# Delta layer on one Trainium2 core: keys projected ahead of the first cross product, sums of squares ahead of the substitution

## The chip, the cores and the metric

One core of a Trainium2 chip runs the whole program. The metric is the device time of one execution in microseconds. The kernel before was run three times: 3184.81 us is the median (3183.59 to 3190.29).

## The reference

Four layers follow one another on a sequence of 4 x 1024 tokens with 256 values each, every one with a layer norm ahead and a residual behind: a delta layer, an expert layer, an attention layer, an expert layer. Only the first is touched. With keys scaled to length 1, it is

```python
K = K / jnp.maximum(jnp.linalg.norm(K, axis=-1, keepdims=True), EPS)
def step(W, inp):
    q_t, k_t, v_t, b_t = inp
    pred = jnp.einsum('bhij,bhj->bhi', W, k_t)
    err = v_t - pred
    W_new = W + b_t[..., None, None] * jnp.einsum('bhi,bhj->bhij', err, k_t)
    o_t = jnp.einsum('bhij,bhj->bhi', W_new, q_t)
    return (W_new, o_t)
```

for 16 heads of 64 values, with `b_t` the sigmoid of a projection of the tokens, and a projection of the answers at the end.

## The kernel before

**Blocks.** The scan over tokens is cut into chunks of 64 tokens. A block is one chunk of two of the four sequences (128 rows on the partitions), so the layer has NB = 32 blocks. Within a chunk the recurrence is a triangular system: its Gram matrix of keys is built, the inverse of the triangular matrix is found, and the rest are matrix products. The inverse is found in two steps. The 16 x 16 blocks on the diagonal are inverted by a forward substitution on VectorE, and larger blocks follow from them with cross products on TensorE.

**Stages and lags.** Each engine has one list of (stage, lag) in the order of its program; `steps` (line 201) goes over s, and in step s runs every stage on block s - lag. Engines meet by semaphores only, so each engine's queue is in the order of its list. In step s the keys and queries of block s are made (lag 0), the Gram matrix and the substitution are those of block s - 1 (lag 1), and the inverse, the answers and the new state are those of block s - 2 (lag 2). The list of TensorE is at line 648, of VectorE at 508, of ScalarE at 395, of SyncE at 295, of POOL at 334.

**From one substitution to the next.** VectorE scales the Gram matrix by the rates (`gram`, L442, tile G). SyncE stores G in HBM (`blocks_out`, L262) and loads its diagonal blocks, one on each partition (`blocks_in`, L268, tile blk). VectorE waits for them (line 454) and runs 15 steps of the substitution, a multiplication (L458) and a sum (L462) each, cut into six pieces with other stages between them. `turn` (L468) copies the result. SyncE stores it (`inverses_out`, L273) and loads it twice in other layouts (`inverses_in`, L281 and L285). POOL expands both (L314 to T16, L320 to TT16), then masks the next G for two levels (`levels`, L304 twice). TensorE's `cross` (L576, recorded at L521, tile chain) waits for T16, VectorE's `keep_x` (L473) reads it, TensorE's `inverse` and ScalarE's `keep_inverse` (L377) follow. SyncE's list also has the store of the results (L293) and the loads of tokens (L230, `tokens` and `residual_rows`), two DMAs each.

**The keys.** TensorE's `keys` (L544) projects block s into banks c_ps; ahead of it, the Gram product of block s - 1, which shares these banks, must have been read by VectorE's `gram` and `causal`. ScalarE's `squares` (L355) reads the banks, VectorE's `sum_squares` sums them (L425) and clamps the sum from below (L427), ScalarE's `norms` (L360) takes the root, VectorE's `keys` takes the reciprocal (L431) and scales (L434, tile K), and TensorE's `turn_keys` (L559) transposes the result. ScalarE's list has `squares`, `keep_rest`, `keep_inverse`, `norms` in this order. After `turn_keys` TensorE has `turn_x` (the next tokens, after VectorE's `normalise`, L411) and `second`, for which VectorE's `add_second` (L479) waits; `solve` follows on TensorE.

Of the kernel before, what the change touches and what calls it, by code (L numbers as in the profile page):

```python
# [95 lines left out]
def delta_layer(nc, consts, x, Wq, Wk, Wv, Wbeta, b_beta, Wout, x1, emptied):  # L96
# [7 lines left out]
    with ExitStack() as ctx:  # L104
# [87 lines left out]
        def since(eng, s, n):  # L192

            if n > 0:
                eng.wait_ge(s, n)
# [5 lines left out]
        def steps(order):  # L201

            for s in range(-1, NB + 3):
                for stage, lag in order:
                    if 0 <= s - lag < NB:
                        stage(s - lag)
# [192 lines left out]
        def _(dve):  # L399
# [50 lines left out]
            def substitute(first, last):  # L450

                def run(b):
                    if first == 1:
                        dve.wait_ge(blk_in, 16 * (b + 1))
                        since(dve, t_out, 16 * b)
                    for t in range(first, last):
                        since(dve, column, COLUMNS * b + 2 * t - 2)
                        dve.tensor_tensor(part[:, 0:t, 0:t], TB2[:, 0, 0:t, 0:t].rearrange("p s c -> p c s"),  # L458
                                          blk[:, 0:t, t].unsqueeze(1).broadcast_to([P, t, t]), ALU.mult
                                          ).then_inc(column, 1)  # L460
                        dve.wait_ge(column, COLUMNS * b + 2 * t - 1)
                        dve.tensor_reduce(TB2[:, 0, t, 0:t], part[:, 0:t, 0:t], AX.X, ALU.add, negate=True  # L462
                                          ).then_inc(column, 1)
                return run
# [40 lines left out]
            for t in range(SUB):  # L505
                dve.memset(TB2[:, 0, t, t:t + 1], 1.0).then_inc(state0, 1)
            dve.wait_ge(state0, 3 + SUB)
            steps([(gram, 1), (causal, 1), (keep_x, 2), (substitute(1, 3), 1), (statistics, -1), (substitute(3, 6), 1),
                   (sum_squares, 0), (substitute(6, 8), 1), (keys, 0), (normalise, -1), (substitute(8, 11), 1),
                   (add_second, 2), (substitute(11, 14), 1), (scale_u, 2), (substitute(14, SUB), 1), (turn, 1),  # L510
                   (rates_z, -1), (residual, 3), (rates, -1), (new_state, 2)])

# [1 line left out]
        def _(pe):  # L514
# [122 lines left out]
            def project(b):  # L637
# [3 lines left out]
                for a in range(HP):  # L641
# [3 lines left out]

            pe.wait_ge(weights, ALL_WEIGHTS)
            pe.wait_ge(state0, 3 + SUB)
            steps([(gram, 1), (values, 2), (cross, 2), (keys, 0), (recall, 2), (inverse, 2), (queries, 0), (first, 2),
                   (turn_keys, 0), (turn_x, -1), (second, 2), (answer_state, 2), (solve, 2), (project, 3), (rates, -1),
                   (answer_new, 2), (new_state, 2)])  # L650
    clear(nc, held)
# [1297 lines left out]
```

## Time and profile before

| | |
|---|---|
| median of the three runs | 3184.81 us |
| the profiled execution | 3183.32 us, its span 3181.5 us |
| mean granted TensorE clock | 0.958 of full speed |
| TensorE matmuls busy over the span | 2900.1 us, 91% |
| VectorE busy over the span | 1674.1 us, 53% |
| ScalarE busy over the span | 1161.0 us, 36% |
| POOL busy over the span | 423.1 us, 13% |

Shares over the span are means over four layers. The delta layer takes about the first third: the substitutions (L458) run from 49.5 to 1055.2 us. What a change in it is worth is read from that stretch alone, and there from the waits and from the timelines of single engines over one block. Busy time on TensorE is modelled: its matmuls overlap.

### The profile page before, as it was taken

The page shows a single profiled execution, that of the slowest core. Times are in us where ns is not written, and L with a number is a line of the kernel's source. Part 1 is how long each engine was busy: PE and PEld are TensorE (multiplying, and loading weights), DVE is VectorE, ACT ScalarE, POOL GpSimd, SP SyncE. Part 2 cuts the span into 40 slices and gives each one's busy share as a digit, 9 for nine tenths or more (in the row PEclk, how much of TensorE's full clock was granted, in tenths as well). Part 3 has the DMA queues.
Part 4 walks back from the last instruction along what each step waited for, and adds up shares of the span by engine and source line. Part 5 has one row for each costly group of instructions (what it writes and reads, how often), then busy time and mean ns, then how long its engine had stood idle before and what let it go on. Part 6 is the DMA issues. An engine that isn't in the chain of part 4 may idle for free. (4 is left out here: it accounts for less than half of the span.)

```text
span 3181.5 us, 75458 instructions
## 1 busy us (share of the span) xinstructions
PE 2900.1 (91%) x32168; PEld 1846.5 (58%) x32168; DVE 1674.1 (53%) x3857; ACT 1161.0 (36%) x1978; POOL 423.1 (13%) x272
## 2 busy tenths in 40 slices
PE   5989898998899647999699999999999999999979
PEld 3767676767677545777444445444554445454556
DVE  3656565656666432222356554666556664656531
ACT  2333232323232110000355553555435553555421
POOL 1232323222222242111000000000000000000011
PEclk8999999999999757999899999999999999999979
DMA  5232323232332442220400001000010000000123
GB/s 173 46 57 43 62 43 62 43 60 45 52 53 45 103 147 89 83 83 18 109 1 1 1 1 40 1 1 13 1 40 1 1 6 1 27 1 1 67 84 109
DMA packets 363375, 144.16 MB, mean 45 GB/s; under 512 B 284746, under 2 KB 351157, under 8 KB 363041
## 3 DMA queue, kind: packets, MB, share of 16 engines
q1 hardware_dynamic: 340226, 100.95, 14.5%
q10 hardware_dynamic: 17056, 27.26, 2.5%
q0 software_dynamic: 5760, 11.12, 1.0%
q8 instruction: 256, 4.19, 0.5%
q14 instruction: 77, 0.63, 0.1%
HBM read 83.78 MB, written 59.48 MB: 45 GB/s over the span
## 5 line engine op out<-in xcount | busy, mean ns | idle before, releaser
L1449 ACT ACTIVATE at_E<-at_ring,at_ntop 128x1024 f32<-128x1024 f32 x512 | 571.0, 1115 | 722.3 <-DVE at_ntop L1548 722.2
L1548 DVE TENSOR_REDUCE at_ntop<-at_ring 128x1 f32<-128x1024 f32 x512 | 603.2, 1220 | 246.6 <-PE at_ring L1829 246.5
L1829 PE MATMUL at_ring<-m_rows,at_K 64*128 64x512 f32 x2048 | 510.3, 617 | 3.0 <-ACT at_E L1449 2.6
L1866 PE MATMUL at_mix<-at_E,at_Vs 128*64 128x512 f32 x2048 | 495.9, 605 | 0.0
L1829 PEld LDWEIGHTS at_ring<-m_rows,at_K 64*128 64x128 f32 x2048 | 176.8, 186 | 331.2 <-issue 167.6
L1785 PEld LDWEIGHTS at_ring<-m_w,m_w 128*128 128x128 f32 x1016 | 173.8, 190 | 203.4 <-issue 189.4
L1785 PE MATMUL at_ring<-m_w,m_w 128*128 128x256 f32 x1016 | 287.6, 407 | 0.6 <-ACT m_w L1431 0.6
L1866 PEld LDWEIGHTS at_mix<-at_E,at_Vs 128*64 128x64 f32 x2048 | 124.2, 136 | 181.2 <-issue 156.8
L458 DVE TENSOR_TENSOR dl_part<-dl_TB,dl_blk 128x1 f32<-128x1 f32 (+14 forms) x480 | 151.8, 316 | 130.0 <-DMA dl_blk<-dl_g_blocks 119.9
L1555 DVE RECIPROCAL at_rsum<-at_esum 128x2 f32<-128x2 f32 x256 | 42.3, 165 | 273.2 <-ACT at_E L1449 268.8
L355 ACT ACTIVATE dl_sq<-dl_low 128x1024 f32<-128x1024 f32 x32 | 32.8, 1024 | 413.9 <-PE dl_low L544 413.9
L314 POOL TENSOR_TENSOR dl_T<-dl_TS,dl_cst 128x1024 f32<-128x1024 f32 x32 | 60.6, 1892 | 758.8 <-DMA dl_TS<-dl_t_blocks 758.8
L1792 PEld LDWEIGHTS at_ring<-m_w,m_w 128*128 128x128 f32 x1016 | 148.8, 191 | 10.4
L304 POOL TENSOR_TENSOR dl_B<-dl_G,dl_cst 128x1024 f32<-128x1024 f32 x64 | 149.3, 2354 | 40.1 <-DVE dl_G L442 40.1
L1792 PE MATMUL at_ring<-m_w,m_w 128*128 128x128 f32 x1016 | 153.6, 275 | 0.0
L1022 PE MATMUL m_bank<-m_rowsT,m_w 128*128 128x320 f32 x512 | 142.3, 439 | 0.5 <-DVE m_rowsT L935 0.5
L840 ACT ACTIVATE m_hid<-m_bank 128x320 f32<-128x320 f32 x64 | 28.0, 437 | 312.6 <-PE m_bank L1022 312.6
L1040 PE MATMUL m_bank<-m_w,m_hid 128*128 128x256 f32 x640 | 139.5, 379 | 0.7 <-DVE m_hid L950 0.7
L544 PE MATMUL dl_low<-dl_wk,dl_xc 128*128 128x512 f32 x256 | 137.6, 687 | 2.6 <-DVE dl_PT L447 2.6
L1040 PEld LDWEIGHTS m_bank<-m_w,m_hid 128*128 128x128 f32 x640 | 121.0, 190 | 17.3 <-issue 1.2
L1407 POOL DMA_INDIRECT slots<-at_row,at_slot_in x32 | 31.4, 981 | 713.7 <-DVE at_slot_in L1653 705.5
L462 DVE TENSOR_REDUCE dl_TB<-dl_part 128x1 f32<-128x1 f32 (+14 forms) x480 | 115.0, 240 | 16.5
(220 smaller groups left out, 4016.2 us busy)
## 6 DMA issues: line engine op xcount, KB each, us to landing
dl_g_blocks<-dl_G SPq DMA_DIRECT2D x64, 256.0 KB, 3.9
m_w<-L_ffn_W ACTq DMA_DIRECT2D x16, 1024.0 KB, 7.7
m_w<-L_ffn_w ACTq DMA_DIRECT2D x10, 1024.0 KB, 6.4
dl_t_blocks<-dl_TB SPq DMA_DIRECT2D x32, 256.0 KB, 2.7
slots<-dl_empty SPq DMA_DIRECT2D x25, 260.0 KB, 8.1
m_w<-L_ffn_w SPq DMA_DIRECT2D x6, 1024.0 KB, 8.6
m_rows<-slots SPq DMA_DIRECT2D x8, 650.0 KB, 4.2
dl_x_ln<-L_attn_x SPq DMA_DIRECT2D x64, 64.0 KB, 3.8
```

The costliest lines, as they stand in the source:

```text
L304: pool.tensor_tensor(heads(dst[:, b % 2]), heads(G[:]), by_head(cst[:, C_LVL + l * C:C_LVL + (l + 1) * C]), ALU.mult).then_inc(done, 1)
L458: dve.tensor_tensor(part[:, 0:t, 0:t], TB2[:, 0, 0:t, 0:t].rearrange("p s c -> p c s"), blk[:, 0:t, t].unsqueeze(1).broadcast_to([P, t, t] ...
L462: dve.tensor_reduce(TB2[:, 0, t, 0:t], part[:, 0:t, 0:t], AX.X, ALU.add, negate=True).then_inc(column, 1)
L544: last = pe.matmul(c_ps[:, i], xc[:, b % NXC, k], wk[:, k, i * 512:(i + 1) * 512], start=(k == 0), stop=(k == KD - 1))
L1022: product = pe.matmul(bank[2 + n % 4][:, 0:half], w1[:, u, k, f * P:(f + 1) * P], rowsT[:, k, q * half:(q + 1) * half], start=(k == 0), st ...
L1040: product = pe.matmul(bank[6 + j % 2][0:rp, 0:D], hid[:, f, j * rp:(j + 1) * rp], w2[:, u, f], start=(f == 0 and not biased), stop=(f == F ...
L1449: act.activation(E[:, i], ring[(2 * g + h) % 3][:].rearrange("p i s -> p (i s)"), ACT.Exp, bias=ntop[:, i:i + 1], accum_out=esum[:, i:i + ...
L1548: dve.tensor_reduce(ntop[:, i:i + 1], ring[(2 * g + h) % 3][:].rearrange("p i s -> p (i s)"), AX.X, ALU.max, negate=True).then_inc(ntop_ok, 1)
L1785: last = pe.matmul(ps, w[:, k, a * P:(a + 1) * P], xT[b % 2][:, k, cols], start=(k == 0), stop=(k == KD - 1))
L1792: last = pe.matmul(ps, xT[b % 2][:, k, t * P:(t + 1) * P], wv[:, k, a * P:(a + 1) * P], start=(k == 0), stop=(k == KD - 1))
L1829: last = pe.matmul(ring[(2 * g + h) % 3][:, q], K[HEAD[h], n % 2, t * P:(t + 1) * P], Q[HEAD[h], n % 2, q * 512:(q + 1) * 512], start=True ...
L1866: last = pe.matmul(mix[HEAD[h], q], Vs[:, i], E[:, i, q * 512:(q + 1) * 512], start=(t == 0), stop=(t == TB - 1))
```

## The change

In VectorE's list `sum_squares` moves from behind `substitute(3, 6)` to ahead of `substitute(1, 3)`, that is ahead of the wait for the diagonal blocks, and `keys` (root's reciprocal and scaling) from behind `substitute(6, 8)` to behind `substitute(3, 6)`. In TensorE's list `keys` moves from behind `cross` to ahead of it, directly behind `values`. The lists of ScalarE, POOL and SyncE stay as they are.

```diff
--- before.py
+++ after.py
@@ -505,8 +505,8 @@
             for t in range(SUB):
                 dve.memset(TB2[:, 0, t, t:t + 1], 1.0).then_inc(state0, 1)
             dve.wait_ge(state0, 3 + SUB)
-            steps([(gram, 1), (causal, 1), (keep_x, 2), (substitute(1, 3), 1), (statistics, -1), (substitute(3, 6), 1),
-                   (sum_squares, 0), (substitute(6, 8), 1), (keys, 0), (normalise, -1), (substitute(8, 11), 1),
+            steps([(gram, 1), (causal, 1), (keep_x, 2), (sum_squares, 0), (substitute(1, 3), 1), (statistics, -1), (substitute(3, 6), 1), (keys, 0),
+                   (substitute(6, 8), 1), (normalise, -1), (substitute(8, 11), 1),
                    (add_second, 2), (substitute(11, 14), 1), (scale_u, 2), (substitute(14, SUB), 1), (turn, 1),
                    (rates_z, -1), (residual, 3), (rates, -1), (new_state, 2)])
 
@@ -645,7 +645,7 @@
 
             pe.wait_ge(weights, ALL_WEIGHTS)
             pe.wait_ge(state0, 3 + SUB)
-            steps([(gram, 1), (values, 2), (cross, 2), (keys, 0), (recall, 2), (inverse, 2), (queries, 0), (first, 2),
+            steps([(gram, 1), (values, 2), (keys, 0), (cross, 2), (recall, 2), (inverse, 2), (queries, 0), (first, 2),
                    (turn_keys, 0), (turn_x, -1), (second, 2), (answer_state, 2), (solve, 2), (project, 3), (rates, -1),
                    (answer_new, 2), (new_state, 2)])
     clear(nc, held)
```

## Rows read from the trace of the kernel before

**Rows 1.** One VectorE instruction that runs once a block, line 447 (durations in ns, starts in us).

```profile
L447 DVE TENSOR_TENSOR dl_PT<-dl_low,dl_cst x32: 1212/1215/1217, 41.6 to 1034.1; 128x1024 f32<-128x1024 f32 x32
```

**Rows 2.** Waits from 60 to 1060 us (us in total, times, longest us).

```profile
DVE dl_part L458 <- DMA dl_blk<-dl_g_blocks: 113.3, 31, 4.8
...
PE dl_chain L521 <- POOL dl_T L314: 61.9, 30, 2.7
...
DVE dl_R L479 <- PE dl_chain L521: 15.0, 31, 1.4
```

**Rows 3.** Timeline of SyncE's queue, 604 to 638.5 us (start us, us, engine line op).

```profile
605.62 1.92 SPq L293 DMA_DIRECT2D x<-dl_y  x2
607.59 0.59 SPq L273 DMA_DIRECT2D dl_t_blocks<-dl_TB  x1
609.96 0.37 SPq L281 DMA_DIRECT2D dl_TS<-dl_t_blocks  x1
610.37 2.33 SPq L285 DMA_DIRECT2D dl_TTS<-dl_t_blocks  x2
612.74 1.56 SPq L262 DMA_DIRECT2D dl_g_blocks<-dl_G  x2
614.34 2.49 SPq L230 DMA_DIRECT2D dl_x_ln<-L_attn_x  x2
616.87 2.24 SPq L230 DMA_DIRECT2D dl_x_res<-L_attn_x  x2
619.20 0.53 SPq L268 DMA_DIRECT2D dl_blk<-dl_g_blocks  x1
```

**Rows 4.** Waits of SyncE's queue, 60 to 1060 us.

```profile
SPq L268 <- DMA dl_g_blocks<-dl_G: 2.7, 4, 0.8
SPq L262 <- DVE dl_G L442: 1.1, 1, 1.1
```

**Rows 5.** Timeline of VectorE, the same block (in brackets: idle before, and releaser).

```profile
616.39 1.23 DVE L473 TENSOR_TENSOR dl_X<-dl_chain,dl_cst 128x1024 f32<-128x1024 f32 x1 [4.54 <-PE dl_chain L521]
622.41 0.16 DVE L458 TENSOR_TENSOR dl_part<-dl_TB,dl_blk 128x1 f32<-128x1 f32 x1 [4.79 <-DMA dl_blk<-dl_g_blocks]
...
624.74 1.21 DVE L425 TENSOR_REDUCE dl_ss<-dl_sq 128x16 f32<-128x1024 f32 x1
625.99 0.17 DVE L427 TENSOR_SCALAR dl_ssc<-dl_ss 128x16 f32<-128x16 f32 x1
626.07 0.21 DVE L458 TENSOR_TENSOR dl_part<-dl_TB,dl_blk 128x36 f32<-128x36 f32 x1
...
630.98 1.22 DVE L479 TENSOR_TENSOR dl_R<-dl_R,dl_chain 128x1024 f32<-128x1024 f32 x1 [0.30 <-PE dl_chain L521]
...
637.38 0.37 DVE L468 COPY dl_TB<-dl_TB 128x256 f32<-128x256 f32 x1
```

**Rows 6.** Busy time by engine in that block (engine, busy us, count; clock, DMA).

```profile
604.60:637.40 32.80, 28.65 (x727) 22.34 (x726) 19.80 (x51) 10.31 (x13) 8.39 (x4) 1.00 0.30 51
```

**Rows 7.** Timeline of TensorE, the same block.

```profile
609.36 3.65 PE L594 MATMUL dl_rest<-dl_wv,dl_xc 128*64 128x512 f32 x16
615.16 1.16 PE L521 MATMUL dl_chain<-dl_T,dl_B 64*64 64x64 f32 x64 [2.14 <-POOL dl_T L314]
616.25 3.70 PE L544 MATMUL dl_low<-dl_wk,dl_xc 128*128 128x512 f32 x8
```

**Rows 8.** Timeline of ScalarE, the same block.

```profile
622.04 1.02 ACT L377 ACTIVATE dl_TT<-dl_chain 128x1024 f32<-128x1024 f32 x1
623.09 1.28 ACT L360 ACT_TABLE_LOAD   x1
626.19 0.22 ACT L360 ACTIVATE dl_kn<-dl_ssc 128x16 f32<-128x16 f32 x1 [1.82 <-DVE dl_ssc L427]
```

**Rows 9.** Timelines of VectorE and of POOL about 1043 us, the last substitution.

```profile
1043.08 1.79 DVE L458 TENSOR_TENSOR dl_part<-dl_TB,dl_blk 128x1 f32<-128x1 f32 x1 [2.18 <-DMA dl_blk<-dl_g_blocks]
...
1040.20 4.66 POOL L304 TENSOR_TENSOR dl_B<-dl_G,dl_cst 128x1024 f32<-128x1024 f32 x2
```

## The prediction

> **What bounds the kernel now.** The change touches only the delta layer, so I first asked how long one of its 32 blocks takes. One VectorE instruction that runs once a block spans 992.5 us over 31 blocks, 32.0 us each [rows 1]. Then I asked which wait ends last. In the list of waits VectorE idles 3.65 us a block (113.3 over 31) ahead of the first instruction of the substitution, until the DMA with the diagonal blocks lands [rows 2]. So I followed that DMA back in the timeline of SyncE's queue [rows 3]. Between two substitutions it issues, nearly end to end: store (605.62), inverses out (607.59), inverses in (609.96 and 610.37), Gram blocks out (612.74), two loads of tokens (614.34, 616.87), blocks in (619.20). The one real gap is the landing of the inverses, 608.18 to 609.96. The others are 0.04 to 0.09 us, although a transfer's wait may have ended long before: over 31 blocks the issue of the blocks waited for its source 4 times, 2.7 us in all, and the issue of the Gram blocks waited for VectorE once, 1.1 us [rows 4]. The blocks then land and the substitution runs from 622.41 to the copy that closes it, 637.38 to 637.75 [rows 5]. The copy releases the inverses' way out, so this is a loop: VectorE's substitution with all that is queued inside it (15.3 us) and SyncE's issues (the other 16.7 us) make the 32 us. TensorE's share of time is high but it isn't the loop: in a block of 32.8 us it is busy 28.65 [rows 6], and it waits 2.0 us a block (61.9 over 31) for POOL's expanded inverse ahead of the cross product [rows 2].
>
> Beside it: the Trainium skill, page "DMA: Bandwidth & Descriptors", section "Issuing engines are not separate DMA queues", has the sequencer's time to initiate a DMA as usually small relative to the DMA itself. Here the trace disagrees: issuing two token loads holds the queue for 2.49 us [rows 3].
>
> **The change part by part.** Nothing is added or removed; two stages move on VectorE and one on TensorE. No DMA moves and no stage of POOL or ScalarE does.
>
> *VectorE, sum of squares.* It now sits inside the substitution, from 624.74 to 626.07, when the next step of it starts: 1.33 us [rows 5]. It moves ahead of the wait for the blocks, into idle time. Off the loop: -1.33 us. It needs cover there, and this is the point that can fail. Ahead of it stand the keys on TensorE, its squares on ScalarE (1.02, the size of the row at 622.04 [rows 8]) and keep_x.
>
> *TensorE, keys ahead of the cross product.* Keys cost 3.70 us [rows 7]. They now run behind the values; these end at 613.01, so keys would end at 616.71. The cross product went at 615.16 and now waits until then [rows 7]. A mean block has 2.0 us of idle there, so the cross product and keep_x (1.23 us) come 3.70 - 2.0 = 1.70 us later. Nothing is lost for TensorE: keys fill its idle time and recall, inverse and the rest follow in an unbroken row. The squares are ready before keep_x ends, since they need only 1.02 us behind the keys while the cross product (1.16) and keep_x (1.23) take 2.4 [rows 5, 7]. So VectorE's idle time has to hold 1.33 us of sums and 1.70 us of delay: 3.03 of 3.65, 0.6 us to spare. In the block shown it is 4.79 - 1.33 - (3.70 - 2.14) = 1.9. Blocks whose idle is 0.6 under the mean have none to spare. Since the loop gets shorter for SyncE and TensorE alike (the Gram product follows from add_second, which moves earlier with the substitution), this margin stays. I take 0.15 us a block as lost where the two chains meet; the bounds are 0 and 0.6 (the whole of the margin once more).
>
> *VectorE, clamp of the sum.* The 0.17 us instruction at line 427 [rows 5] comes at a time when POOL may still run its two level masks. What such an overlap can do is seen in one late block: the first substitution instruction, 0.16 us elsewhere, took 1.79 us and ended when POOL's mask did (1040.20 + 4.66 = 1044.86) [rows 9]. That is a multiplication of two operands, the clamp has one; the nearest row is still this one. If it is held, it ends with POOL's mask, which in most blocks ends near the landing of the blocks (in the late block it ended after it), so what is lost is about its own length and a start, 0.2 us, in the blocks where POOL is the later. Bounds 0 and 0.25 a block; I take 0.1, for half of the blocks.
>
> Beside it: the Trainium skill, page "SBUF — State Buffer", section "Who interferes with whom", lets a tensor_scalar from SBUF to SBUF enter a mode that takes the port pair shared with GpSimd, while a tensor_reduce never does. By that rule the clamp is held and the sum is 0.1 us a block less gain; without it, 3 us more gain in all. No row here shows a clamp beside a mask.
>
> *VectorE, scaling of keys, three stages earlier.* It stays inside the substitution, behind step 5 in place of step 7, and costs the same. Does its wait for the root bite? VectorE gets there 2.4 us after the substitution's start (624.74 - 622.41, where the sum begins today, plus the end of step 5). keep_x ends about 1.95 us ahead of the start (1.33 and the 0.6 to spare); behind it come inverse (1.16, as the cross product), keep_inverse (1.02), the table load (1.28) and the root (0.22): it is ready at +1.7 [rows 5, 7, 8]. No wait; with no margin left it would be 0.0 to 0.1. The gain is behind it: TensorE turns the scaled keys, turns tokens and runs the second product, and VectorE waits for that product ahead of add_second: 15.0 us over 31, 0.48 a block [rows 2], 0.30 in this one [rows 5]. With keys two substitution steps earlier the turned keys are out of the way before xn is there, and the second product ends about when VectorE arrives. Bounds 0 and 0.48; I take 0.30, the value of the block shown.
>
> *Sum.* 1.33 + 0.30 - 0.15 - 0.10 = 1.38 us a block. 31 steps hold both a substitution and a sum: 43 us. All behind the layer only starts earlier. TensorE must keep the new pace, 32.0 - 1.4 = 30.6: its 28.65 busy, plus an estimated 0.3 each for three waits that no order hides (recall, 1.16 as its like, covers all but that of keep_x's 1.23 and its semaphores; the answers cover the same of add_second; and one copy of the answers) is 29.6 [rows 5 to 7]. It can, with 1 us over. The profiled execution took 3183.3, 1.5 below the median of the three runs; from the median 3184.8 - 43 gives about **3141 us**. With all bounds at their best (1.81 a block, 56 us) it is 3129, with the 0.30 not gained and nothing else worse (1.0 to 1.1 a block) some 3152; every bound at its worst at once (0.48 a block) would be 3170.
>
> **The rivals.** *TensorE takes over.* Its order is then a second loop at nearly the same length. The 28.65 is from a block at full clock. If some 1.7 us of short gaps stay beside the 29.6, half of what the 32.8 of that block has beyond its busy time and those (3.2), a block takes 31.3 and the gain is 0.7: 22 us, 3163. For: it is within 1 us. Against: the waits named have their causes moved earlier. Chance 0.18.
>
> *Slower: the cross product becomes the bound.* VectorE's queue then stands at keep_x and the sums, not at the blocks. If blocks arrived, or could arrive, before keep_x is done, moving the sums gains nothing (they are run ahead of the substitution in place of inside), and the 1.70 us by which the cross product is late is added: 53 us, 3238. It decides from where the chain Gram product, values, keys, cross, keep_x, sums is 1.9 us longer than I added up (0.6 of margin and the 1.33 that is then given back). For: sums stand in order ahead of the substitution, with no way past. Against: 3.65 us of waiting for a DMA. Chance 0.05. The page on DMAs named above, with issue time small, would end here: the loads of rows 3 would cost the queue little, blocks would land before keep_x ends, and the time would be the 3238 worked out here; the trace has the opposite.
>
> *No change.* Another issue of SyncE's or POOL's masks hold the start of the substitution, so that the 1.33 is turned into a longer wait. A shorter substitution releases the copy earlier, and all issues hang on it; only the Gram blocks' issue could then find its source late. It found it late once in 31 blocks [rows 4], and G follows add_second, which moves earlier too. 3185, chance 0.07.
>
> *More gain.* All of 1.81 a block and fewer dips of the clock (1.00 in the block of rows 6, a few are lower) with TensorE less idle: 3127. Chance 0.07. The forecast itself: 0.63.
>
> **How the numbers follow.** The forecast's own range is 3129 to 3152; to reach 8 in 10 the range goes on to the rival of TensorE, 3165, and leaves out slower, no change and the far end of more gain. A measurement of this kernel can tell 0.2%, 6.4 us, from none. Faster: 0.63 + 0.18 + 0.07 = 0.88. Same: 0.07. Slower: 0.05.
>
> **What would show it.** Right: the wait for the blocks ahead of the substitution falls from 3.65 to under 1 us; TensorE's wait for POOL's inverse is near 0; the substitution from first instruction to copy is 13.6 to 14.0 us in place of 15.3; the instruction of line 447 repeats every 30.6 us; the wait ahead of add_second is under 0.2. The clamp, if held, lasts up to 2 us in place of 0.17. Wrong: VectorE idle ahead of the sums for squares, with no wait for the DMA behind them (TensorE's loop or the slower rival); a new wait for the root ahead of the scaling; a wait of SyncE for G ahead of the Gram blocks; or a wait for the blocks as long as before.

## The result and the profile after

The kernel with the change took 3143.73 us in the median, beside 3184.2 for the kernel before. The ratio is 0.9868, with a 95% interval of 0.985 to 0.9887: 1.3% faster, 40 us. The forecast was 3141. One of the four executions ran in a slower state (3213.96 us at a lower granted clock) and is left out of the ratio.

The instruction that runs once a block (answers to [rows 1]):

```profile
L447 DVE TENSOR_TENSOR dl_PT<-dl_low,dl_cst x32: 1214/1215/1218, 41.6 to 996.8; 128x1024 f32<-128x1024 f32 x32
```

955.2 us over 31 blocks are 30.81 us a block, 1.21 less than before, and 31 times that is 37.5 us: the gain lies in this layer.

The waits from 60 to 1020 us (us in total, times, longest; answers to [rows 2]):

```profile
PE dl_low L559 <- DVE dl_K L434: 21.2, 17, 1.9
...
DVE dl_part L458 <- DMA dl_blk<-dl_g_blocks: 13.9, 8, 2.3
...
PE dl_chain L521 <- DVE dl_X L473: 12.4, 30, 0.4
POOL dl_TT L320 <- DMA dl_TTS<-dl_t_blocks: 9.7, 14, 1.1
...
DVE dl_rkn L431 <- ACT dl_kn L360: 3.9, 10, 0.8
PE dl_chain L521 <- POOL dl_T L314: 3.6, 1, 3.6
...
DVE dl_R L479 <- PE dl_chain L521: 2.1, 3, 1.0
```

The wait for the blocks ahead of the substitution fell from 3.65 us a block to 0.45, and only 8 of 31 blocks have one. TensorE's wait for POOL's inverse is gone (61.9 us before, 3.6 now), and so is the one ahead of add_second (15.0, now 2.1). New or longer are small waits for the root (3.9 us in 10 blocks, 1.7 in 6 before) and of POOL for the turned inverses (9.7 us in 14 blocks, 0.2 in one before; the next part needs it).

What starts the substitution now is seen in the timeline of VectorE, with POOL's below it (answers to [rows 5]):

```profile
600.92 1.22 DVE L473 TENSOR_TENSOR dl_X<-dl_chain,dl_cst 128x1024 f32<-128x1024 f32 x1 [5.96 <-PE dl_chain L521]
602.07 1.21 DVE L425 TENSOR_REDUCE dl_ss<-dl_sq 128x16 f32<-128x1024 f32 x1
603.31 2.11 DVE L427 TENSOR_SCALAR dl_ssc<-dl_ss 128x16 f32<-128x16 f32 x1
605.33 0.15 DVE L458 TENSOR_TENSOR dl_part<-dl_TB,dl_blk 128x1 f32<-128x1 f32 x1
...
607.65 0.25 DVE L431 RECIPROCAL dl_rkn<-dl_kn 128x16 f32<-128x16 f32 x1
607.93 1.23 DVE L434 TENSOR_TENSOR dl_K<-dl_low,dl_rkn 128x1024 f32<-128x1024 f32 x1
...
598.86 1.89 POOL L320 TENSOR_TENSOR dl_TT<-dl_TTS,dl_cst 128x1024 f32<-128x1024 f32 x1 [0.49 <-DMA dl_TTS<-dl_t_blocks]
600.71 4.67 POOL L304 TENSOR_TENSOR dl_B<-dl_G,dl_cst 128x1024 f32<-128x1024 f32 x2
```

Keys were projected, squares taken and keep_x done by 602.14, so the sum runs at once (602.07, in the queue's own overlap) and then the clamp. It takes 2.11 us in place of 0.17, and ends at 605.42, when POOL's two masks end (600.71 + 4.67 = 605.38). The first multiplication follows at 605.33 with no wait listed. So the list of waits, which counts idle time only, hides this one: it sits in the *duration* of the clamp. It hides some of the wait for the blocks too, as they can land while the clamp is held. Over all blocks:

```profile
L427 DVE TENSOR_SCALAR dl_ssc<-dl_ss x32: 174/1007/2387, 33.5 to 977.2; 128x16 f32<-128x16 f32 x32
```

The median went from 0.175 to 1.0 us; before, none of the 32 took more than 0.18.

SyncE's queue in the same block (answers to [rows 3]):

```profile
588.68 2.12 SPq L293 DMA_DIRECT2D x<-dl_y  x2
590.85 0.59 SPq L273 DMA_DIRECT2D dl_t_blocks<-dl_TB  x1
593.23 0.37 SPq L281 DMA_DIRECT2D dl_TS<-dl_t_blocks  x1
593.64 1.71 SPq L285 DMA_DIRECT2D dl_TTS<-dl_t_blocks  x2
595.39 2.72 SPq L262 DMA_DIRECT2D dl_g_blocks<-dl_G  x2
598.16 1.89 SPq L230 DMA_DIRECT2D dl_x_ln<-L_attn_x  x2
600.09 1.23 SPq L230 DMA_DIRECT2D dl_x_res<-L_attn_x  x2
601.43 0.53 SPq L268 DMA_DIRECT2D dl_blk<-dl_g_blocks  x1
```

It issues as before, end to end but for the landing of the inverses.

The means say where the 1.2 us came from. This table is worked out from the timelines, as means over the same 25 blocks (the third to the 27th), in us from the start of a substitution:

```
                                   before   after
end of the copy that closes it      15.72   14.07
issue of the inverses in (L281)     20.51   19.15
end of POOL's second mask           32.33   31.28
next substitution                   32.24   31.18
```

The substitution with all inside it is 1.65 us shorter. From there to the issue of the inverses 0.29 us is given back (4.79, now 5.08), from that issue to the next substitution 0.30 (11.73, now 12.03). 1.65 - 0.29 - 0.30 = 1.06 for these blocks. The table also shows what the prediction had not read: POOL's mask ended, on average, within 0.1 us of the substitution's start, *before the change already*, and in 14 of the 32 blocks of that kernel the first multiplication took over 0.25 us in place of its 0.16.

The clock of TensorE changed as well. A dip is here a short stretch in which the granted clock is at the lower of its two levels, 1.2 GHz. The next table, worked out from the timelines, cuts the layer at line 447 and has 30 blocks of each kernel (means in us, number of blocks in brackets). A block has a dip when its mean clock is under 0.99. The last four kernels are those of the experiments below, and the means at full clock are good to about 0.15:

```
                        with a dip   at full clock
before                  33.07 (11)   31.90 (19)
after                   32.13  (3)   30.97 (27)
TensorE's half alone    34.39 (14)   31.90 (16)
before + mask early     32.96 (17)   31.91 (13)
before + both edits     33.28 (13)   31.35 (17)
after + both edits      none         30.50 (30)
```

At full clock the change is worth 0.93 us a block. The rest of its 1.2 goes with the number of blocks that have a dip, 11 before and 3 after. A block that is longer for another reason also has more idle time on TensorE, so this table can't say which part of a longer block the dip caused.

### The profile page after: what moved, and what is told of

Its sections match the earlier page's. It is cut to its first block and busy times, and to the rows that moved or that the text cites. A ratio compares the mean times of both kernels' runs of the same rounds, so it can differ in the third digit from the quotient of the medians.

```text
span 3143.4 us, 75458 instructions
## 1 busy us (share of the span) xinstructions
PE 2893.4 (92%) x32168; PEld 1844.2 (59%) x32168; DVE 1701.4 (54%) x3857; ACT 1165.8 (37%) x1978; POOL 424.1 (13%) x272
## 5 line engine op out<-in xcount | busy, mean ns | idle before, releaser
L458 DVE TENSOR_TENSOR dl_part<-dl_TB,dl_blk 128x1 f32<-128x1 f32 (+14 forms) x480 | 146.3, 305 | 24.1 <-DMA dl_blk<-dl_g_blocks 13.9
L473 DVE TENSOR_TENSOR dl_X<-dl_chain,dl_cst 128x1024 f32<-128x1024 f32 x32 | 39.2, 1225 | 195.5 <-PE dl_chain L521 195.5
L1040 PEld LDWEIGHTS m_bank<-m_w,m_hid 128*128 128x128 f32 x640 | 121.0, 190 | 17.3 <-issue 1.2
L544 PE MATMUL dl_low<-dl_wk,dl_xc 128*128 128x512 f32 x256 | 122.7, 623 | 2.6 <-DVE dl_PT L447 2.6
```

Source lines behind the costliest of these rows:

```text
L544: last = pe.matmul(c_ps[:, i], xc[:, b % NXC, k], wk[:, k, i * 512:(i + 1) * 512], start=(k == 0), stop=(k == KD - 1))
L1040: product = pe.matmul(bank[6 + j % 2][0:rp, 0:D], hid[:, f, j * rp:(j + 1) * rp], w2[:, u, f], start=(f == 0 and not biased), stop=(f == F ...
```

## The experiments

Each ratio is to the kernel before on the same chip; three chips were used, for the first four kernels, the next four and the last four, so kernels of different groups are compared by ratio. "Us a block" is always from the instruction of line 447 (or its copy), as above, and so from one profiled execution.

**One half alone: TensorE.** VectorE's list is as before.

```diff
-            steps([(gram, 1), (values, 2), (cross, 2), (keys, 0), (recall, 2), ...
+            steps([(gram, 1), (values, 2), (keys, 0), (cross, 2), (recall, 2), ...
```

> Keys ahead of the cross product on TensorE alone; VectorE's list as before. My theory (the loop is the substitution with what is queued inside it, and SyncE's issues): the sum of squares still stands inside the substitution, so a block stays at 32.0 us and the time within 6 us of the kernel before (ratio 0.998 to 1.002); the wait for the blocks falls from 3.65 to about 2 us because keep_x is later. Rival (TensorE's idle time of 2.0 us a block was worth something by itself): 0.3 us a block or more, 10 us faster.

Neither: 3200.6 us, ratio 1.0069 (1.0045 to 1.0093), 32.72 us a block. Half of the change makes the kernel *slower*. The waits of TensorE, and one block in TensorE's and VectorE's timelines:

```profile
PE dl_low L559 <- DVE dl_K L434: 67.4, 28, 4.5
...
573.94 1.16 PE L521 MATMUL dl_chain<-dl_R,dl_TT 64*64 64x64 f32 x64
578.89 1.97 PE L559 MATMUL dl_low<-dl_cst,dl_K 128*128 128x128 f32 x8 [3.78 <-DVE dl_K L434]
580.65 0.64 PE L528 MATMUL dl_rest<-dl_cst,dl_xn 128*128 128x128 f32 x2
581.21 1.62 PE L521 MATMUL dl_chain<-dl_Y,dl_B 64*64 64x64 f32 x64
...
582.91 1.22 DVE L479 TENSOR_TENSOR dl_R<-dl_R,dl_chain 128x1024 f32<-128x1024 f32 x1 [1.86 <-PE dl_chain L521]
```

TensorE has its keys, cross product and queries done early, and then stands for the scaled keys, which are still behind step 7 of the substitution: 67.4 us in 28 blocks, 17.3 in 19 before. In this block it idles 3.78 us. The eight transposes behind it take 1.97 us in place of 1.09, the second product 1.62 in place of 1.16, and VectorE waits 1.86 us ahead of add_second, inside the substitution. The granted clock goes with it:

```profile
572.00:605.00 33.00, 28.16 (x691) 21.80 (x690) 20.11 (x49) 8.73 (x12) 8.70 (x5) 0.95 0.29 50
605.00:637.00 32.00, 29.98 (x754) 23.54 (x754) 20.07 (x49) 11.11 (x14) 7.60 (x5) 1.00 0.31 52
```

The third value from the right is the clock: 0.95 over this block, in the next it is 1.00. From 574 to 578.9 us it is 1.00, from 578 to 583 us it is 0.66: in the stretch behind the idle time the clock was at the lower of its two levels, 1.2 GHz. From 110 to 1000 us the mean clock is 0.97 here, 0.98 before and 1.00 after the change. The loss is all in the blocks with a dip: by the table above the others take 31.90 us, as before, and those with one 34.4 in place of 33.1.

**The other half alone: VectorE.** TensorE's list is as before, VectorE's as after.

> Sum of squares and scaling moved on VectorE alone; TensorE's keys again behind the cross product. Theory: sums cannot run before keys, squares are done, so VectorE stands at the squares: T16 is ready about 5.2 us after the issue of its load (24.3 us after the start of the substitution), cross 1.1, keys 3.7, squares 1.1, sums 1.4 give 31.7: the block is 31.7 to 32.1 us, the time 3174 to 3187, with the wait ahead of the sum of squares in place of the wait for the blocks. Rival (the move on VectorE is all that counts): as the changed kernel, 3142.

3162.91 us, ratio 0.9944 (0.9926 to 0.9963), 31.44 us a block: between the two, 11 us below the theory's range. The wait is the expected one, and the block is 0.3 us shorter than the least that I had added up:

```profile
DVE dl_ss L425 <- ACT dl_sq L355: 119.1, 30, 5.1
...
PE dl_chain L521 <- POOL dl_T L314: 61.0, 29, 3.5
```

VectorE stands 4.0 us a block at the squares (119.1 over 30) and the wait for the blocks is not in the list at all. TensorE waits for POOL as before. So the two halves give +22 us and -18 us alone and -40 us together: they are not a sum. The lists of waits show why: with the keys early and VectorE as before, TensorE waits for the scaled keys; with the sums early and TensorE as before, VectorE waits for the squares.

**The scaling of keys back at its old place.** The sum stays ahead of the substitution.

```diff
-                   (sum_squares, 0), ..., (substitute(3, 6), 1), (keys, 0),
-                   (substitute(6, 8), 1), (normalise, -1),
+                   (sum_squares, 0), ..., (substitute(3, 6), 1),
+                   (substitute(6, 8), 1), (keys, 0), (normalise, -1),
```

> The changed kernel with the scaling of keys at its old place, behind step 7 of the substitution. Theory: the wait ahead of add_second comes back, 0.3 to 0.4 us a block (2.1 us in all now, 15.0 before): 9 to 13 us slower than the changed kernel, 3151 to 3155. Rival (the scaling's place does not matter, the sum alone did it): within 3 us of the changed kernel.

3155.72 us, ratio 0.9933 (0.9907 to 0.9959), 31.16 us a block: 0.35 more than the changed kernel. The wait ahead of add_second is back and TensorE again waits for the scaled keys:

```profile
DVE dl_R L479 <- PE dl_chain L521: 21.4, 30, 1.9
...
PE dl_low L559 <- DVE dl_K L434: 38.2, 24, 2.7
```

21.4 us over 30 is 0.7 a block. Scaling late is slower: the interval lies above that of the changed kernel (0.9907 against 0.9887 at the nearest ends). How much slower is less sure, 11 us by the length of a block (0.35 over 31) and 20 by the ratios, where 9 to 13 were expected. Of the five executions the profiled one is the fastest.

**The clamp out of POOL's way.** It becomes a stage of its own, behind the first piece of the substitution.

```diff
-(sum_squares, 0), (substitute(1, 3), 1), (statistics, -1),
+(sum_squares, 0), (substitute(1, 3), 1), (clamp, 0), (statistics, -1),
```

> The changed kernel with the clamp of the sum (0.17 us before, now 1.0 us in the median and up to 2.4) moved behind the first piece of the substitution. Theory A (POOL's masks hold whatever comes first on VectorE's queue, the clamp or the first multiplication): nothing is gained, within 4 us of the changed kernel, and the first multiplication lasts 0.2 to 2 us where the clamp did. Theory B (the clamp's 1.0 us is the clamp's own, and is lost): 0.5 us a block or more, 15 us faster.

Theory A: 3139.07 us, ratio 0.9868 (0.9841 to 0.9896), the same ratio as with the change, 30.76 us a block.

```profile
L429 DVE TENSOR_SCALAR dl_ssc<-dl_ss x32: 163/165/174, 33.0 to 977.6; 128x16 f32<-128x16 f32 x32
...
L460 DVE TENSOR_TENSOR dl_part<-dl_TB,dl_blk x480: 134/296/1979, 50.0 to 1016.1; 128x1 f32<-128x1 f32 x32, 128x16 f32<-128x16 f32 x32, 128x49 f32<-128x49 f32 x32, 128x100 f32<-128x100 f32 x32
```

The clamp (L429 here) takes 0.16 us again, and the first multiplication (one of the 480 of L460) is held in its place: longer than 0.25 us in 19 of 32 blocks, against 6 in the changed kernel, up to 1.98 us. VectorE also waits for the landing of the blocks in 30 blocks again, 41.1 us in all, beside 13.9 in 8. So the clamp's 1.0 us is not the clamp's cost: without it in front, the first multiplication waits for the landing, or is held by POOL's mask, about as long.

**POOL's and SyncE's edits on the changed kernel.** These four ran on one chip. The first is the changed kernel itself.

> The changed kernel itself once more, as the yardstick for the three that run beside it: ratio to the kernel before 0.985 to 0.989, 30.8 us a block.

3144.71 us, ratio 0.9878 (0.9863 to 0.9893), 30.90 us a block.

POOL waits for the inverses most of the time with the next G at hand, so its first mask can go ahead of them:

```diff
-            steps([(expand, 2), (expand_turned, 2), (levels, 1)])
+            steps([(first_level, 1), (expand, 2), (expand_turned, 2), (second_level, 1)])
```

> The changed kernel with POOL's first level mask run ahead of the two expansions, in the time in which POOL waits for the inverses; the second mask stays behind. Theory (in the changed kernel the end of POOL's second mask starts the substitution: it ends 0.05 us after the first multiplication's start in most blocks, and VectorE's clamp is held to it): POOL ends 2.3 us earlier, the clamp takes 0.17 us again, and the landing of the blocks, some 3.15 us behind an issue at 27.3, becomes the bound: 30.5 us in place of 31.2, 0.6 us a block, 19 us faster than the changed kernel (ratio 0.981). Rival (the landing of the blocks or TensorE's loop ends at the same time anyway): within 4 us of the changed kernel.

3135.16 us, ratio 0.9844 (0.983 to 0.9857), 30.51 us a block: in the direction of the theory, but 9.5 us faster than the changed kernel beside it where 19 were expected, 0.4 of the 0.6 us a block. VectorE waits for the landing in 30 of 31 blocks again, 36.6 us in all, and the first multiplication is never held.

The load of the diagonal blocks ahead of the token loads:

```diff
-            steps([(blocks_out, 1), (tokens, -2), (residual_rows, 2), (blocks_in, 1), (store, 3),
+            steps([(blocks_out, 1), (blocks_in, 1), (tokens, -2), (residual_rows, 2), (store, 3),
```

> The changed kernel with SyncE's load of the diagonal blocks issued ahead of the two loads of tokens. Theory (POOL's mask starts the substitution): the blocks land about 1 us earlier and nothing is gained, within 4 us of the changed kernel. Rival (SyncE's issues are still the loop, as before the change): up to 1 us a block, 30 us faster.

3140.19 us, ratio 0.9877 (0.986 to 0.9895), 30.66 us a block: nothing clear of the noise, as the theory has it. The medians are 4.5 us apart, just over the 4 that I allowed, and the executions of this kernel spread from 3136.6 to 3149.6.

Both:

> The changed kernel with both edits, the first mask ahead of the expansions and the blocks' load ahead of the token loads. Theory: POOL's end and the landing are both out of the way, so that the sums on VectorE (keep_x ends at 28.4, sums 1.4 behind) or TensorE's loop set the block: 29.8 to 30.0 us, 1.1 us a block less, 34 us faster than the changed kernel (3108, ratio 0.976); waits of VectorE for TensorE's cross product then stand ahead of every substitution. Rival (TensorE's loop is already the bound at 30.8): as the changed kernel.

3127.16 us, ratio 0.9821 (0.9807 to 0.9834), 30.25 us a block, 17.5 us below the changed kernel on the same chip, half of the 34 that I expected. This is the fastest kernel of the study.

```profile
DVE dl_part L460 <- DMA dl_blk<-dl_g_blocks: 21.8, 26, 1.8
DVE dl_rkn L433 <- ACT dl_kn L362: 11.0, 13, 1.3
...
SPq L268 <- DMA dl_g_blocks<-dl_G: 103.3, 31, 4.7
```

SyncE now waits 3.3 us a block for the Gram blocks to land in HBM before it can issue their load (103.3 over 31), so of the 3 us of token loads only a part is won. VectorE's wait for the landing is 0.7 us a block, and the wait for the root has grown (11.0).

**The same edits on the kernel before.**

> The kernel before the change, with POOL's first mask run ahead of the expansions and nothing else. It asks whether the reading of the prediction (landing of the blocks alone ends the wait) held before the change. In that trace the blocks' landing starts the first multiplication, but POOL's second mask ends at the same time on average (0.04 us from a block's 32.2), and in 13 of 32 blocks the first multiplication is held by it, 0.3 us in the mean. Theory (POOL was a second bound nearly tied with the landing): the hold goes, 0.3 us a block, 5 to 10 us faster (ratio 0.997 to 0.9985). Rival (the landing alone was the bound): ratio 0.999 to 1.001.

The kernel with the early mask took 3184.3 us, ratio 1.0014 (1.0005 to 1.0022): neither. The hold is gone (the first multiplication is 0.16 us in all blocks, 0.44 in the mean before), and yet a block takes 32.19 us. From 60 to 1000 us TensorE's wait for T16 went from 57.4 us to 66.7 and the wait for the root from 1.4 to 6.4 (9 times). At full clock a block takes 31.91 us, as before, so taking the hold away gained nothing there; what differs is that 17 blocks have a dip in place of 11.

> The kernel before the change, with SyncE's load of the blocks issued ahead of the loads of tokens and nothing else. Theory (landing and POOL's mask tied): the blocks land 0.5 to 1 us earlier, but the first multiplication is then held by POOL's mask in most blocks, its median rising from 0.16 to 0.5 us or more, and 0.1 us a block at most is gained (ratio 0.998 to 1.0). Rival (SyncE's issues alone are the loop, as the prediction had it): 0.5 us a block or more, 15 to 30 us faster (ratio below 0.995).

3178.4 us, ratio 0.9991 (0.9981 to 1.0), 31.99 us a block: the theory's figure. The wait for the landing falls by a third (109.5 us from 60 to 1000 us before) and most of the time goes into the hold:

```profile
DVE dl_part L458 <- DMA dl_blk<-dl_g_blocks: 74.8, 29, 3.5
...
L458 DVE TENSOR_TENSOR dl_part<-dl_TB,dl_blk x480: 135/300/2059, 49.8 to 1054.4; 128x1 f32<-128x1 f32 x32, 128x16 f32<-128x16 f32 x32, 128x49 f32<-128x49 f32 x32, 128x100 f32<-128x100 f32 x32
```

The first multiplication takes over 0.25 us in 30 of 32 blocks, 1.3 us in the mean and 2.06 at most.

> The kernel before the change with both edits, of POOL and of SyncE. With the changed kernel under the same two edits (ratio 0.9821) it gives what the change is worth when neither of them bounds. Theory: the landing is 0.7 us earlier and not held: 0.6 to 0.8 us a block, ratio 0.992 to 0.994, so that the change is worth 1.0% to 1.2% beside it, a little less than the 1.2% without, since the sums then end close to the landing. Rival (TensorE is near its own loop with the edits): the change is worth less than 0.8% there.

3173.78 us, ratio 0.9974 (0.9963 to 0.9984), 31.88 us a block: a quarter of a per cent, and my 0.6 to 0.8 us a block was wrong. The hold is gone (0.16 us in the mean) and the wait for the landing is down to 72.3 us in 29 blocks, from 109.5. Where did the time go?

```profile
DVE dl_R L481 <- PE dl_chain L523: 22.5, 29, 0.9
DVE dl_rkn L433 <- ACT dl_kn L362: 17.9, 19, 1.3
```

The substitution starts earlier and then stands inside for the root (17.9 us, 1.4 before over the same stretch) and ahead of add_second (22.5, 13.3 before). The root comes behind cross product, **keys**, recall, inverse and keep_inverse. From the issue of the inverses in (L281) to the end of keep_inverse, the mean of 25 blocks is 13.8 us in the kernel before and 11.9 after the change: the cross product starts 1.4 us later behind the keys, and the inverse comes earlier by more. So the change makes this chain 1.9 us shorter, half of the 3.7 us of keys.

Dips have a part in it too. At full clock the two edits gain 0.55 us a block (31.90 to 31.35), near the 0.6 that I expected at least; in the blocks with a dip they gain nothing, and the wait for the root is 1.17 us a block there, 0.25 in the others. With these edits the change is worth 0.9821 / 0.9974 = 0.985, 1.5% (the two ratios are from different chips), more than the 1.2% without them (0.9878 on the chip of the 0.9821): the rival of this experiment, less than 0.8%, falls too. But at full clock it is worth 0.85 us a block with the edits and 0.93 without, so the larger gain goes with the dips: 13 blocks with one, then none.

**The Gram blocks out ahead of the turned inverses.** On the fastest kernel, the load of the turned half (L285 before) moves behind `blocks_out`.

```diff
-            steps([(blocks_out, 1), (blocks_in, 1), (tokens, -2), ...
+            steps([(blocks_out, 1), (turned_in, 2), (blocks_in, 1), (tokens, -2), ...
```

> The changed kernel with both edits, and the turned half of the inverses loaded behind the store of the Gram blocks, not ahead of it. The Gram blocks then go out at 20.1 us of the block, when they are scaled, in place of 21.5, and land 1.4 us earlier. Theory: the sums on VectorE end at 29.9 and are the next bound, so 0.5 us a block is gained at most, 10 to 16 us faster than with the two edits (3112 to 3117, ratio 0.977 to 0.979). Rival (the turned inverses come too late: POOL's second expansion then ends near 28.6, when TensorE's inverse wants it, and holds that and the root behind it): no gain, ratio 0.982 or above.

The rival: 3135.3 us, ratio 0.986 (0.9845 to 0.9875), 30.56 us a block, 0.4% slower by the ratios than without it, though the two ran on different chips. TensorE now waits for POOL's second expansion:

```profile
PE dl_chain L528 <- POOL dl_TT L325: 27.0, 24, 1.9
...
DVE dl_part L465 <- DMA dl_blk<-dl_g_blocks: 1.6, 1, 1.6
```

The landing of the blocks is waited for only once. What starts the substitution is POOL's second mask again: it runs behind the later expansion, and the clamp is held in 29 of 32 blocks, 1.46 us in the mean, beside 7 blocks and 0.26 us with the two edits alone.

```profile
L434 DVE TENSOR_SCALAR dl_ssc<-dl_ss x32: 174/1556/2278, 34.0 to 969.0; 128x16 f32<-128x16 f32 x32
```

The second mask ends at 30.8 us of a block of 30.8 here (means of 25 blocks), at 29.2 of 30.5 without this edit.

## Why the prediction came out right, and where its steps were off

**The time and the loop.** 3141 was forecast, 3143.7 measured; a block was to take 30.6 us and takes 30.8. Part of that nearness is luck: the forecast's 1.38 us a block has nothing for the clock, at full clock the gain is 0.93, and fewer blocks with a dip gave back more than half of what was short. The mechanism, sums into VectorE's idle time and a shorter substitution, is what the trace after shows. The halves alone show that TensorE's gains nothing without VectorE's, and VectorE's less than half of the whole without TensorE's.

**The sum of squares, -1.33, and the wait ahead of add_second, -0.30.** Together 1.63. The stretch from the first multiplication to the copy's end fell by 1.65. The wait ahead of add_second fell by 0.41 (0.48 to 0.07), more than I took and within its bounds, and longer waits for the root gave back 0.10; the scaling's place is what did it, worth 0.35 us a block in the third experiment (0.3 to 0.4 expected).

**What is lost where chains meet, 0.15, and the clamp, 0.10.** This is the term that was mis-sized: 0.25 forecast, about 0.6 measured in the 25 blocks (0.29 between the copy and the inverses' issue, 0.30 from there to the substitution). Its reason was off as well. The margin for the sums was put at 0.6 us; the cross product came 1.4 us later, not 1.70, and from keep_x's end to the substitution there are 2.8 us, 1.5 more than the 1.33 of the sums. So the loss is not where the sums meet the blocks. Part of the first may be TensorE's: rates_z, which in VectorE's queue is ahead of the rows that the store waits for, stands for it 16 times, 7.9 us, in place of 11 times, 4.5 us. Part of the second is likely POOL's: it waits 9.7 us for the turned inverses, 0.2 before, 0.3 us a block, and its masks follow behind. Neither was tried alone, nor why the turned inverses land later.

**The clamp.** Forecast: held in half of the blocks, for up to 2 us, at a loss of 0.2 us in each. Measured: over 0.25 us in 28 of 32, 1.2 us in the mean. The cost is nevertheless near nothing, because the first multiplication would have waited or been held as well. The rule of the Trainium skill (page "SBUF — State Buffer", section "Who interferes with whom") agrees with the trace: the tensor_scalar takes up to 2.39 us beside POOL's mask in place of 0.17, and the tensor_reduce in front (L425) keeps its 1.21 us. A multiplication of two operands in SBUF, which the same section has contend with GpSimd's reads, takes up to 2.17 us in the kernel with TensorE's half alone.

**The bound.** Here a step was wrong. I read one wait, the landing of the blocks, as what starts the substitution. POOL's second mask ended at the same time, within 0.1 us on average; I saw its end beside one late block [rows 9] and took it for a matter of the clamp. SyncE's loads moved on the kernel before gave 0.1%, and its 1 us a block turned into a hold of 1.3 us. With the mask moved too, a third chain came up, through cross product, keys and the root. With one of the first two out of the way a block took 32.0 or 32.2 us, with both 31.9 (31.35 at full clock), so the chains ended within a few tenths of one another and no single one explained the 32 us. The change helps with all: it shortens the substitution, on which landing and mask both hang, and the third chain by 1.9 us. That fits the runs, though none of them moves the third chain alone, and it would be why the forecast held although its first step named one bound of three.

**The clock.** I gave "fewer dips" a share of the rival with more gain, at a chance of 0.07. They became fewer (mean clock 0.98, now 1.00) without the gain of that rival, since the rest gained less than forecast. What the dips before cost is not settled: cut at line 447, a block with one took 33.1 us and one without 31.9; cut at the start of the substitution it is 32.5 and 32.1. In the TensorE half alone they come with the largest loss, 34.4 against 31.9; in the block shown the dip falls on the products that VectorE waits for inside the substitution.

**The rivals.** TensorE does not take over; with both edits a block still gets down to 30.25 us. The slower rival's chain shows when the keys stay behind the cross product: VectorE's half alone stands 4.0 us at the squares, and is faster than before even so. "No change" named POOL's masks as what might hold the start of the substitution. They do, but they too hang on the copy that closes the substitution before, so they moved with it (32.33 to 31.28 us of a block). The Trainium skill, page "DMA: Bandwidth & Descriptors", section "Issuing engines are not separate DMA queues", has the sequencer's time to initiate a DMA as usually small relative to the DMA itself. Here the trace disagrees: two token loads hold the queue for 1.89 us, and one lands 2.7 or 3.8 us after its issue (medians of the two kinds before the change).

## What to carry to other kernels

A wait that ends last by the list may be tied with one that no list shows: look at the durations of short instructions, not only at idle time, and move one suspected bound at a time before calling it the bound. Compare blocks at the same clock: a small gain or loss in the mean can lie wholly in how many blocks have a dip. In an order written out by hand, two moves that each look like half of a gain can be worth +22 and -18 us alone and -40 together, so the pair is to be tried as a pair. Work that an in-order queue runs inside a serial stretch is best put ahead of the stretch's own wait, if what it reads can be made ready there; the producer's place moves with it.

## What the runs showed of the hardware that I had not expected

A VectorE instruction on 128x16 elements that takes 0.17 us alone takes up to 2.39 us beside a GpSimd multiplication in SBUF, and the profile books it as busy. TensorE's clock is at 1.2 GHz in the stretch behind an idle time of 3.78 us, and eight transposes then take 1.97 us in place of 1.09. The issue of two DMAs of 64 KB each (token loads) holds SyncE's queue for 1.2 to 2.7 us before the change and up to 3.2 us after it.
